# FFN regions of 292, 512 and 256 columns for all pairs but the first

## The chip, the cores and the metric

The kernel runs on the 8 cores of one Trainium2 chip. Each core takes 8 of the 64 batches and works alone; nothing is exchanged. The metric is the device time in microseconds of the slowest core.

## What is computed

Cut to what matters here (per batch, x is 64 x 1024):

```python
out = cond_net(x, cond)                 # four small modulated 1-D convolutions, 64 channels
base = out @ W_up.T                     # (64 x 1024) @ (1024 x 1024)
logits = out @ gate_w.T + expert_bias   # 4 experts, top 1
z = out @ lora_A.T                      # 4 x 8 low-rank values
delta = (z masked to the top expert) @ lora_B
result = x + base + delta
```

The last four lines are the FFN. For the chip its weights are one matrix of 1060 columns: 4 gate columns and 32 low-rank ones (GA = 36 together), then the 1024 columns of W_up.

## The kernel before

A core's 8 batches are 4 pairs. A pair is 128 rows (2 batches x 64 channels) in the FFN. The two batches of a pair (a = 0, 1) go through the convolutions apart from each other, and the engines follow orders that are written out by hand, one list for each engine; TensorE's is at lines 1364 to 1464. No loop or planner moves anything: each step waits on semaphores and then runs, and what stands behind it in the list waits too.

The steps of pair i on TensorE: `conv_h` (for pairs 2 and 3 `conv_h_middle` and `conv_h_outer`), `make_q`, `make_r`, `conv_y`, then `turn_y` (L1325), which transposes the convolution's result Y into the PSUM tile tB. ScalarE copies tB to YT (L491), VectorE subtracts that copy from tB for a second, low part of YT (L795). Then comes the FFN of the pair, `ffn(j, r, first, end)` (L1328 to L1341), with YT as the stationary operand (128 x 128) and the weights WT as the moving one.

The 1060 columns are split in three regions r, each with a PSUM tile of its own of 512 columns (f0B, f1B, f2B). A region takes 24 products: 8 blocks of the inner dimension x 3 combinations of high and low parts. Each product is one matmul as wide as the region. The table REG (L77) gives each region's first column and width: (0, 292), (292, 384), (676, 384). Region 0 holds the 36 gate and low-rank columns. When its 24 products are done, VectorE picks the expert (`route`, L812 to L829), `turn_z` (L1346) transposes the masked values, ScalarE copies them (L496), and `low_rank` (L1356) adds one matmul to each region. VectorE then adds x and writes the output tile (`add`, L831 to L839).

The order of TensorE from the FFN of pair 1 on is what the change meets. The FFN products are placed between the steps of the convolutions of the next pairs, so that TensorE has work while ScalarE and VectorE make the operands of the next step. The lines that the prediction's steps touch:

- L1414 to L1420: `ffn(1, 0, 0, 12)`, the products 0 to 15 of `ffn(1, 2)`, `make_q(3)`, `ffn(1, 1)`. `make_q(3)` (L1286) waits for `t_lo`, for `r_even` and for `r_odd`: the last two are counted up when the PSUM tile qrB has been read for pair 2, on ScalarE by the second copy of `r_from_psum(2, 1)` (L461), on VectorE by `r_odd_from_psum(2, 1)`.
- L1429 to L1437: `conv_h_middle(3, 1)` (L1248), `conv_h_outer(3, 0)`, `low_rank(1, 0)`, `low_rank(1, 1)`, `turn_y(2, 1)`, the products 16 to 23 of `ffn(1, 2)`, `low_rank(1, 2)`, `conv_h_outer(3, 1)` (L1257), `ffn(2, 0)`. `conv_h_outer(3, 1)` waits for `h_mid_out` (ScalarE's `h_middle(3, 1)`, L417); `ffn(2, 0)` for the low part of YT of pair 2.
- L1439 to L1447: `conv_y(3, 0)`, the products 0 to 7 of `ffn(2, 2)`, `turn_y(3, 0)`, the products 8 to 15 of `ffn(2, 2)`, the first 12 of `ffn(2, 1)`, `turn_z(2)`, `conv_y(3, 1)`. `turn_y(3, 0)` waits for `y_out` (VectorE's `y_from_psum(3, 0)`, L789); `turn_z(2)` for the end of `route(2)` (L829).
- L1448 to L1454: `low_rank(2, 0)`, the last 12 of `ffn(2, 1)`, `low_rank(2, 1)`, `turn_y(3, 1)`, the products 16 to 23 of `ffn(2, 2)`, `low_rank(2, 2)`, `ffn(3, 0)`. `ffn(3, 0)` waits for `yt_lo`, the low part of YT of pair 3.
- L1454 to L1464: pair 3, whose regions run in the order 0, 1, 2 with nothing of another pair between them.

SyncE issues all DMAs. It stores the rows of pairs 0 to 2 when all three regions have been added, and those of pair 3 in two parts (L346 to L349): all columns ahead of region 2, when regions 0 and 1 are added, and then those of region 2. The weights of each region are loaded and split into parts by REG, in time for pair 0; later pairs find all of WT in place.

Of the kernel before, what the change touches and what calls it, by code (L numbers as in the profile page):

```python
# [13 lines left out]
P = 128  # L14
# [6 lines left out]
def adaln_ffn_kernel(  # L21
# [35 lines left out]


    B, _, T = x.shape
    D = P  # L60
    ER = E * R
    PAIRS = B // 2
# [7 lines left out]
    GA = E + ER  # L70
# [4 lines left out]
    M = 6  # L75

    REG = [(0, GA + 2 * P), (GA + 2 * P, 3 * P), (GA + 5 * P, 3 * P)]  # L77

    H_FIRST, H_SECOND, Q_TAB, R_TAB, H_SUM, TABLES = 0, 1, 2, 4, 9, 10
    MIDDLE = 2  # L80
# [6 lines left out]
    with ctx:  # L87
# [151 lines left out]
        def upto(i, a):  # L239

            return 2 * i + a + 1
# [8 lines left out]
        def later(i, a):  # L250

            return 2 * i + a - 1
# [21 lines left out]
        def x_cols(i, a):  # L274
            return X[:, i % 2, a, N:3 * N + 2]
# [16 lines left out]
        def h_planes(a):  # L292
            return H[:, a, 0:OD].rearrange("p (g m) -> p g m", g=3)

        def ffn_part(part, r, c0, c1):
            n0, n = REG[r]
            return WT[:, part, c0:c1, n0:n0 + n]

        def ffn_raw(r, c0, c1):
            half, at, n = c0 // (CH // 2), c0 % (CH // 2), REG[r][1]  # L300
            return raw_slots[2 * r + half][:, at * n:(at + c1 - c0) * n].rearrange("p (c o) -> p c o", o=n)
# [6 lines left out]
        @block.sync  # L308
        def _(sp):
            def load_x(i):  # L310
                sp.dma_start(X[:, i % 2, :, N:3 * N + 2], x_pairs[i]).then_inc(x_landed[i % 2], 16)

            def load_ffn(r, half):
                sp.dma_start(ffn_raw(r, CH // 2 * half, CH // 2 * (half + 1)),
                             (ffn_w0, ffn_w1, ffn_w2)[r][:, CH // 2 * half:CH // 2 * (half + 1), :]
                             ).then_inc(l_ffn[2 * r + half], 16)

            sp.dma_start(mod[:], mods).then_inc(l_mod, 16)
            sp.dma_start(h_tab32, conv_tabs[:, 0:2, :].rearrange("p t o -> p (t o)")).then_inc(l_h_tab, 16)
            sp.dma_start(x_cols(0, 0), x_first[0]).then_inc(x0_landed[0], 16)  # L320
            sp.dma_start(wT[:], conv_in).then_inc(l_conv_in, 16)
            sp.dma_start(x_cols(0, 1), x_first[1]).then_inc(x0_landed[1], 16)
            sp.dma_start(q_tab32, conv_tabs[:, 2:4, :].rearrange("p t o -> p (t o)")).then_inc(l_q_tab, 16)
            sp.dma_start(edge_in[:], conv_edge).then_inc(l_edge, 16)
            sp.dma_start(v_tab[:], conv_tabs[:, 4:7, :]).then_inc(l_v_tab, 16)
            for half in range(2):
                load_ffn(0, half)
            load_x(1)
            for half in range(2):
                load_ffn(1, half)  # L330
            load_ffn(2, 0)
            sp.wait_ge(wt_lo[0], 2)
            load_ffn(2, 1)
            sp.wait_ge(wt_lo[0], 4)
            sp.dma_start(lb_raw, lora_b3).then_inc(l_lora, 16)
            sp.wait_ge(h_psum, upto(0, 1))
            load_x(2)
            sp.wait_ge(wt_lo[1], 4)
            sp.dma_start(XR, x_rows[0]).then_inc(xr_landed, 16)
            sp.wait_ge(xs_lo, later(1, 1))  # L340
            load_x(3)
            for i in range(1, PAIRS):
                sp.wait_ge(added, 3 * i)
                sp.dma_start(out_rows[i - 1], OUT[:, (i - 1) % 2, :]).then_inc(out_stored[(i - 1) % 2], 16)
                sp.dma_start(XR, x_rows[i]).then_inc(xr_landed, 16)
            cut = REG[2][0] - GA  # L346
            for n, cols in ((2, slice(0, cut)), (3, slice(cut, T))):
                sp.wait_ge(added, (PAIRS - 1) * 3 + n)
                sp.dma_start(out_rows[PAIRS - 1][:, cols], OUT[:, (PAIRS - 1) % 2, cols]).then_inc(out_stored[(PAIRS - 1) % 2], 16)  # L349
            last = (PAIRS - 1) % 2  # L350
            sp.wait_ge(out_stored[last], 16 * ((PAIRS - 1) // 2 + 2))
            sp.wait_ge(out_stored[1 - last], 16 * (PAIRS // 2))
# [34 lines left out]
        def _(act):  # L387
# [110 lines left out]
            def ffn_hi(r, half):  # L498
                act.wait_ge(l_ffn[2 * r + half], 16)
                c0, c1 = CH // 2 * half, CH // 2 * (half + 1)  # L500
                nc.scalar.activation(ffn_part(HI, r, c0, c1), ffn_raw(r, c0, c1), ACT.Copy).then_inc(wt_hi, 1)  # L501
# [184 lines left out]
        def _(dve):  # L686
# [111 lines left out]
            def ffn_lo(r, c0):  # L798
                dve.wait_ge(wt_hi, 2 * r + c0 // (CH // 2) + 1)
                nc.vector.tensor_tensor(ffn_part(LO, r, c0, c0 + 2), ffn_raw(r, c0, c0 + 2),  # L800
                                        ffn_part(HI, r, c0, c0 + 2).bitcast(F32), ALU.subtract).then_inc(wt_lo[r], 1)
# [29 lines left out]
            def add(j, r):  # L831
                dve.wait_ge(f_psum, 3 * j + r + 1)
                if r == 0:
                    dve.wait_ge(xr_landed, 16 * (j + 1))
                    if j >= 2:
                        dve.wait_ge(out_stored[j % 2], 16 * (j // 2))
                n0, n = REG[r]
                lo = max(n0, GA)
                nc.vector.tensor_tensor(OUT[:, j % 2, lo - GA:n0 + n - GA], fB[r][:, lo - n0:n],  # L839
                                        XR[:, lo - GA:n0 + n - GA], ALU.add).then_inc(added, 1)  # L840
# [236 lines left out]
            q_split(2, 1)  # L1077
            scale_t(3, 0)
            add(0, 0)
            yt_out(1, 1)  # L1080
            add(0, 1)
            add(0, 2)
            x_differences(3, 0)
            h_from_psum(2, 0)
# [51 lines left out]
        def _(pe):  # L1136
# [191 lines left out]
            def ffn(j, r, first_product, end):  # L1328
                if first_product == 0:
                    if j:  # L1330
                        pe.wait_ge(added, 3 * j - 2 + r)
                    pe.wait_ge(yt_lo, upto(j, 1))
                n0, n = REG[r]
                for k in range(first_product, end):
                    c, (w, m) = k // 3, PASS[k % 3]
                    if j == 0 and k % 6 == 0:
                        pe.wait_ge(wt_hi, 2 * r + k // (FP // 2) + 1)
                        pe.wait_ge(wt_lo[r], k // 6 + 1)
                    mm = pe.matmul(fB[r][:, 0:n], YT[:, j % 2, w, c, :], WT[:, m, c, n0:n0 + n], start=(k == 0), stop=(k == FP - 1))  # L1339
                if r == 0 and end == FP:  # L1340
                    mm.then_inc(z_psum, 1)  # L1341
# [7 lines left out]
            def low_rank(j, r):  # L1349
                if r == 0:  # L1350
                    if j == 0:
                        pe.wait_ge(bt_ready, 1)
                    pe.wait_ge(zt_ready, j + 1)
                n0, n = REG[r]
                lo = max(n0, GA)
                pe.matmul(fB[r][:, lo - n0:n], zT[:], BT[:, lo - GA:n0 + n - GA], start=False, stop=True,  # L1356
                          skip_group_check=True).then_inc(f_psum, 1)
# [25 lines left out]
            make_r(1)  # L1383
            conv_h(1, 1)
            ffn(0, 0, 0, 6)
            ffn(0, 2, 0, 6)
            ffn(0, 2, 6, 8)
            ffn(0, 2, 8, 12)
            ffn(0, 2, 12, 14)
# [18 lines left out]
            turn_y(1, 1)  # L1408
            conv_h_outer(2, 1)
            low_rank(0, 0)  # L1410
            low_rank(0, 1)
            low_rank(0, 2)
            make_r(2)
            ffn(1, 0, 0, 12)  # L1414
# [111 lines left out]
```

## Time and profile before

| what | value |
|---|---|
| time, median of 3 runs | 112.93 us (112.82 to 125.61) |
| the profiled execution's own time | 113.38 us |
| its span on the slowest core (core 5) | 111.6 us |
| spans of the eight cores | 110.2 to 111.6 us |
| mean granted TensorE clock | 1.000 (core 2: 0.997) |

The span runs from the first to the last instruction of a core; the time of the execution has 1.8 us more around it. In the rows, PE is TensorE's matmuls, PEld its weight loads, DVE VectorE, ACT ScalarE and SPq SyncE's queue. Each row of a timeline has a start and a length in us. Matmuls are pipelined: the record of one is longer than the distance to the next, so that the pace of a group is read from the start of the group to the start of the next one, over its count.

### The profile page before, as it was taken

Reading aid. Unit: us, or ns where it says so; the run is one execution under the profiler, and the core shown is the slowest. Engines: PE = TensorE matmul, PEld = TensorE weight load, DVE = VectorE, ACT = ScalarE, POOL = GpSimd, SP = SyncE. Lnnn points to the kernel's source line nnn. Section 1 sums busy time; section 2 is a strip of 40 time slices with the busy share of each in tenths; the row PEclk is TensorE's granted clock in tenths of the full one; section 3 lists DMA queues with packets and bytes.
Section 4 is the critical chain, followed back from the end, with each engine's and each line's share of the span. In section 5 each row is a group of like instructions: output and inputs, shape, how many; then the busy total and the mean of one; then the engine's idle time right before and its main releaser. Section 6 shows DMA issues by size and latency. Waiting matters only on the chain.

```text
span 111.6 us, 1968 instructions; the slowest of 8 cores (110.2 to 111.6 us)
## 1 busy us (share of the span) xinstructions
PE 106.7 (96%) x715; PEld 101.9 (91%) x715; DVE 81.3 (73%) x190; ACT 60.6 (54%) x113; POOL 3.7 (3%) x26
## 2 busy tenths in 40 slices
PE   6997999999999999999999999999999999999990
PEld 6876789998998999999999999999999999999980
DVE  3138899979769999999999995998997803512301
ACT  5149897989699494689248635596526130200000
POOL 5001000002000000000000000000000000000000
PEclk9999999999999999999999999999999999999999
DMA  3799999978600000280047000000007500084021
GB/s 84 109 267 285 296 308 315 328 189 261 206 9 6 0 0 0 28 349 0 6 151 210 15 0 6 0 0 0 3 0 214 157 10 0 0 225 151 18 106 70
DMA packets 4185, 12.23 MB, mean 110 GB/s; under 512 B 432, under 2 KB 1072, under 8 KB 4176
## 3 DMA queue, kind: packets, MB, share of 16 engines
q1 hardware_dynamic: 4176, 12.10, 36.2%
q8 instruction: 6, 0.10, 0.4%
q14 instruction: 3, 0.02, 0.1%
HBM read 10.00 MB, written 2.10 MB: 108 GB/s over the span
## 4 chain that ended last, share of the span: by engine, by line
PE 86%; DMA 5%; DVE 4%; SPq 1%; issue 1%; DVEq 0%
PE f2B L1339 15%; PE f1B L1339 15%; PE f0B L1339 12%; PE yB L1312 8%; DMA wT<-conv_in 5%; PE qrB L1298 5%; PE tB L1325 3%; PE f1B L1236 3%; PE yB L1236 3%; PE qrB L1286 3%; PE h1B L1312 2%; PE h0B L1312 2%; PE h1B L1207 2%; PE h1B L1273 1%; PE h0B L1273 1%; PE h1B L1257 1%
## 5 line engine op out<-in xcount | busy, mean ns | idle before, releaser
L1339 PE MATMUL f2B<-WT,YT 128*128 128x384 f32 x96 | 18.3, 340 | 0.0
L1339 PE MATMUL f1B<-WT,YT 128*128 128x384 f32 x96 | 17.9, 338 | 0.0
L1339 PEld LDWEIGHTS f1B<-WT,YT 128*128 128x128 f32 x96 | 16.5, 188 | 0.1
L1339 PEld LDWEIGHTS f2B<-WT,YT 128*128 128x128 f32 x96 | 16.4, 188 | 0.1
L1339 PE MATMUL f0B<-WT,YT 128*128 128x292 f32 x96 | 14.0, 298 | 0.0
L1339 PEld LDWEIGHTS f0B<-WT,YT 128*128 128x128 f32 x96 | 13.1, 188 | 0.4 <-issue 0.2
L1312 PE MATMUL yB<-G,RR 128*128 128x256 f32 x72 | 9.6, 282 | 0.0
L1312 PEld LDWEIGHTS yB<-G,RR 128*128 128x128 f32 x72 | 9.0, 189 | 0.0
L491 ACT ACTIVATE YT<-tB 128x512 fp32r<-128x512 f32 x8 | 4.7, 592 | 7.6 <-PE tB L1325 7.6
L789 DVE SCALAR_TENSOR_TENSOR Y<-yB,d_all,mid 128x510 f32<-128x510 f32 x6 | 4.5, 749 | 5.2 <-PE yB L1312 5.2
L450 ACT ACTIVATE G<-H 128x771 fp32r<-128x771 f32 x6 | 5.1, 850 | 3.9 <-DVE H L753 3.9
L795 DVE TENSOR_TENSOR YT<-tB,YT 128x512 fp32r<-128x512 f32 x8 | 5.5, 685 | 2.4 <-ACT YT L491 2.4
L800 DVE TENSOR_TENSOR WT<-stage,WT 128x584 fp32r<-128x584 f32 (+1 forms) x8 | 6.6, 856 | 0.0
L1140 PE MATMUL f2B<-warm 128*128 128x128 f32 x22 | 5.4, 436 | 1.1 <-DVE warm L702 1.1
L496 ACT ACTIVATE zT<-tB 96x128 fp32r<-96x128 f32 x4 | 1.1, 272 | 9.7 <-PE tB L1346 9.5
L1298 PE MATMUL qrB<-Q,stat 128*128 128x256 f32 x45 | 6.1, 287 | 0.0
L1140 PEld LDWEIGHTS f2B<-warm 128*128 128x128 f32 x22 | 4.8, 329 | 1.1 <-DVE warm L702 1.1
L758 DVE TENSOR_TENSOR G<-H,G 128x771 fp32r<-128x771 f32 x6 | 5.7, 953 | 0.0
L782 DVE TENSOR_TENSOR RR<-R,RR 128x768 fp32r<-128x768 f32 x6 | 5.7, 951 | 0.0
L1298 PEld LDWEIGHTS qrB<-Q,stat 128*128 128x128 f32 x45 | 5.5, 189 | 0.1
L403 ACT ACTIVATE XS<-X,s 128x768 fp32r<-128x768 f32 x4 | 3.7, 929 | 3.2 <-DVE X L721 3.2
L501 ACT ACTIVATE WT<-stage 128x1168 fp32r<-128x1168 f32 (+1 forms) x4 | 5.3, 1331 | 0.0
(189 smaller groups left out, 200.7 us busy)
## 6 DMA issues: line engine op xcount, KB each, us to landing
rows<-x SPq DMA_DIRECT2D x4, 512.0 KB, 5.0
X<-x_pairs SPq DMA_DIRECT2D x3, 514.0 KB, 6.9
rows<-ffn_w SPq DMA_DIRECT2D x2, 768.0 KB, 13.9
stage<-ffn_w SPq DMA_DIRECT2D x2, 768.0 KB, 11.1
out<-rows SPq DMA_DIRECT2D x3, 512.0 KB, 3.7
stage<-ffn_w SPq DMA_DIRECT2D x2, 584.0 KB, 9.2
X<-x_first SPq DMA_DIRECT2D x2, 257.0 KB, 5.9
stage<-lora_b SPq DMA_DIRECT2D x1, 384.0 KB, 6.0
```

What stands on the lines that cost most here:

```text
L450: nc.scalar.activation(G[:, a, HI, :, 0:N + 1], h_planes(a), ACT.Copy).then_inc(h_hi, 1)
L491: nc.scalar.activation(YT[:, i % 2, HI, :, C * a:C * a + C], tB[:, :].rearrange("p (c o) -> p c o", o=C), ACT.Copy).then_inc(yt_hi, 1)
L501: nc.scalar.activation(ffn_part(HI, r, c0, c1), ffn_raw(r, c0, c1), ACT.Copy).then_inc(wt_hi, 1)
L758: nc.vector.tensor_tensor(G[:, a, LO, :, 0:N + 1], h_planes(a), G[:, a, HI, :, 0:N + 1].bitcast(F32), ALU.subtract).then_inc(h_lo, 1)
L782: nc.vector.tensor_tensor(RR[:, a, LO, :], R32[:, a, :], RR[:, a, HI, :].bitcast(F32), ALU.subtract).then_inc(r_lo, 1)
L795: nc.vector.tensor_tensor(yt[:, LO, :, :], tB[:, :].rearrange("p (c o) -> p c o", o=C), yt[:, HI, :, :].bitcast(F32), ALU.subtract).then_i ...
L800: nc.vector.tensor_tensor(ffn_part(LO, r, c0, c0 + 2), ffn_raw(r, c0, c0 + 2), ffn_part(HI, r, c0, c0 + 2).bitcast(F32), ALU.subtract).the ...
L1140: pe.matmul(bank[:, 0:P], warm[:], warm[:], start=True, stop=True)
L1236: mm = pe.matmul(y0B[a][:, N * f:N * f + N], R32[:, a, P * (3 - t):P * (4 - t)], h, start=(t == 0), stop=(t == 3))
L1298: mm = pe.matmul(dst[:, :, C * r:C * r + 2 * C], stat[:, w, R_TAB + t, :], Q[:, :, m, :].rearrange("p a (j f c) -> p f a j c", f=2, c=C)[: ...
L1312: mm = pe.matmul(dst, RR[:, a, w, P * taps[t]:P * taps[t] + P], G[:, a, m, g, t:t + N], start=(n == 0 and t == 0), stop=(n == 2 and t == 1))
L1339: mm = pe.matmul(fB[r][:, 0:n], YT[:, j % 2, w, c, :], WT[:, m, c, n0:n0 + n], start=(k == 0), stop=(k == FP - 1))
```

## The change

A second table, REG_LATER, holds regions of 292, 512 and 256 columns: region 1 takes 128 columns over from region 2. Pair 0 goes by REG as before, pairs 1 to 3 by REG_LATER, in `ffn`, `low_rank` and `add`. The place at which the last pair's output is parted follows the new table (column 768 instead of 640). The orders of all engines, the waits and the counts of the products stay as they are.

```diff
     REG = [(0, GA + 2 * P), (GA + 2 * P, 3 * P), (GA + 5 * P, 3 * P)]
+    REG_LATER = [(0, GA + 2 * P), (GA + 2 * P, 4 * P), (GA + 6 * P, 2 * P)]
...
+        def region(j, r):
+            return REG_LATER[r] if j else REG[r]
...
-            cut = REG[2][0] - GA
+            cut = region(PAIRS - 1, 2)[0] - GA
...
# in add(j, r), ffn(j, r, first_product, end) and low_rank(j, r):
-                n0, n = REG[r]
+                n0, n = region(j, r)
```

## Rows read from the trace of the kernel before

**Rows 1.** The page: busy time (us, share of span, instructions) and granted clock in 40 slices.
```profile
PE 106.7 (96%) x715; PEld 101.9 (91%) x715; DVE 81.3 (73%) x190; ACT 60.6 (54%) x113; POOL 3.7 (3%) x26
...
PEclk9999999999999999999999999999999999999999
```

**Rows 2.** The page's chain of waits: share of the span by engine.
```profile
PE 86%; DMA 5%; DVE 4%; SPq 1%; issue 1%; DVEq 0%
```

**Rows 3.** Timeline, 54 to 112 us, TensorE (start, us, engine line, out<-in, count).
```profile
57.99 2.94 PE L1339 MATMUL f2B<-WT,YT 128*128 128x384 f32 x16
...
60.77 1.21 PE L1286 MATMUL qrB<-TT,stat 128*128 128x384 f32 x6
...
61.82 4.33 PE L1339 MATMUL f1B<-WT,YT 128*128 128x384 f32 x24
...
68.51 1.77 PE L1339 MATMUL f0B<-WT,YT 128*128 128x292 f32 x12
...
70.11 0.60 PE L1325 MATMUL tB<-ident,Y 128*128 128x128 f32 x4
...
78.12 0.87 PE L1257 MATMUL h1B<-XS,stat 128*128 128x256 f32 x6
...
78.83 3.40 PE L1339 MATMUL f0B<-WT,YT 128*128 128x292 f32 x24
...
89.55 0.27 PE L1346 MATMUL tB<-ident,zm 128*96 128x128 f32 x1
```

**Rows 4.** Timeline, 74.2 to 75.4 us: a wait that ends late.
```profile
73.55 1.02 DVE L713 SCALAR_TENSOR_TENSOR XS<-X,s,XS 128x768 fp32r<-128x768 f32 x1
...
74.48 0.27 PE L1346 MATMUL tB<-ident,zm 128*96 128x128 f32 x1
...
74.63 0.62 PE L1248 MATMUL h1B<-XS,stat 128*128 128x256 f32 x3
...
75.08 0.51 PE L1257 MATMUL h0B<-XS,stat 128*128 128x256 f32 x3
```

**Rows 5.** Timeline, 54 to 112 us, ScalarE ahead of make_q(3).
```profile
59.73 0.47 ACT L461 ACTIVATE R<-qrB,E 64x256 f32<-64x256 f32 x1
```

**Rows 6.** Timeline, 54 to 112 us, ahead of conv_h_outer(3, 1) and ffn(2, 0).
```profile
77.30 0.47 ACT L417 ACTIVATE h_mid<-h1B,b0d 128x256 f32<-128x256 f32 x1
77.56 0.69 DVE L795 TENSOR_TENSOR YT<-tB,YT 128x512 fp32r<-128x512 f32 x1
```

**Rows 7.** Timeline, 54 to 112 us, around turn_y(3, 0) and route(2).
```profile
84.43 0.75 DVE L789 SCALAR_TENSOR_TENSOR Y<-yB,d_all,mid 128x510 f32<-128x510 f32 x1 [0.84 <-PE yB L1312]
...
85.64 0.60 PE L1325 MATMUL tB<-ident,Y 128*128 128x128 f32 x4
...
88.85 0.19 DVE L829 TENSOR_TENSOR zm<-zm 128x32 fp32r<-128x32 f32 x1
```

**Rows 8.** Timeline, 94.1 to 112 us, from turn_y(3, 1) to region 0.
```profile
94.19 0.60 PE L1325 MATMUL tB<-ident,Y 128*128 128x128 f32 x4
...
95.46 0.69 DVE L795 TENSOR_TENSOR YT<-tB,YT 128x512 fp32r<-128x512 f32 x1 [2.37 <-ACT YT L491]
...
96.02 0.34 PE L1356 MATMUL f2B<-BT,zT 96*128 96x384 f32 x1
...
96.29 3.44 PE L1339 MATMUL f0B<-WT,YT 128*128 128x292 f32 x24
...
99.57 2.24 PE L1339 MATMUL f1B<-WT,YT 128*128 128x384 f32 x12
```

**Rows 9.** The output: additions by tile (min/median/max ns), the last one, DMA issues (KB, us).
```profile
L839 DVE TENSOR_TENSOR rows<-f0B,rows x4: 415/416/425, 54.7 to 104.2; 128x256 f32<-128x256 f32 x4
...
108.71 0.56 DVE L839 TENSOR_TENSOR rows<-f2B,rows 128x384 f32<-128x384 f32 x1 [3.63 <-PE f2B L1356]
...
out<-rows SPq DMA_DIRECT2D x1, 320.0 KB, 2.2
out<-rows SPq DMA_DIRECT2D x1, 192.0 KB, 1.9
```

More of the change, by code:

```diff
@@ L1332, in ffn @@
                     pe.wait_ge(yt_lo, upto(j, 1))
-                n0, n = REG[r]
+                n0, n = region(j, r)
                 for k in range(first_product, end):
@@ L1353, in low_rank @@
                     pe.wait_ge(zt_ready, j + 1)
-                n0, n = REG[r]
+                n0, n = region(j, r)
                 lo = max(n0, GA)
```

## The prediction

> **What bounds the kernel now.** I read the page first. TensorE is busy 96% of the span, VectorE 73%, ScalarE 54%, and the granted clock stays in its top tenth from end to end [rows 1], that is the level of 2.4 GHz. The chain of waits gives TensorE 86% of the span and other engines almost nothing [rows 2]. So the time is TensorE's own stream, and whatever lengthens it or stops it counts in full. The next view is the timeline of TensorE with all that its waits hang on, since the change moves work between groups of this stream whose order is fixed.
>
> **The pace of matmuls by width.** Sixteen products of 384 columns run from 57.99 to 60.77: 173.8 ns each. Twelve of 292 run from 68.51 to 70.11: 133.3 ns. Six of 256 run from 78.12 to 78.83: 118.3 ns [rows 3]. At 2.4 GHz the columns alone would take 160.0, 121.7 and 106.7 ns, so there are 12 to 14 ns on top. The line through the 384 and 256 rows has 0.434 ns a column, 55.5 ns for 128 columns. No row of 512 exists. By the line a matmul of 512 takes 229.3 ns. From below: 213.3 for the columns plus the least extra, 11.6, is 224.9. From above: the six matmuls of 384 columns of `make_q(3)` take 1.05 us, 175 ns each [rows 3], which with 118.3 gives a slope of 0.443 and 231.7 for 512. I take 229.3, since its two rows are of this very operation or of the same pace.
>
> **The volume of work.** For each of pairs 1 to 3, 24 products and one low-rank matmul of region 1 gain 55.5 ns each and as many of region 2 lose 55.5: the sum is 0. With the two bounds it is 72 x (-4.4) = -0.3 us to 72 x 2.4 = +0.2 us. Nothing is won or lost in the volume. What is left is where the work stands: region 2 is cover at places where TensorE would otherwise wait, and this cover shrinks by a third. Region 1 grows at other places, and what it gives there is of use only where something waited, which is nowhere.
>
> **What a late operand costs.** One place shows it. `conv_h_middle(3, 1)` stands behind VectorE's L713, which ends at 74.57. Its first matmul is recorded at 74.63, but the three take until 75.08, 0.45 us where 3 x 0.118 = 0.35 is their pace, because the weight load could not run ahead [rows 4]. The first counts as starting at 75.08 - 0.354 = 74.73, 0.16 us after the release. A second place is `ffn(3, 0)`: VectorE's L795 ends at 96.15; 24 products at 133.3 ns back from 99.57 start at 96.37, 0.22 us after it [rows 8]. So an operand must be ready 0.16 us ahead of a step with its late wait on the weight load alone, and 0.22 us where several semaphores are waited for. The bare release, 74.57 to 74.63, is 0.06; that is the lower bound for a lag, 0.22 the upper.
>
> **Stall B, make_q(3).** The 16 products of `ffn(1, 2)` ahead of it shrink by 16 x 55.5 = 0.89 us. Nothing before them changes. ScalarE's second copy out of qrB ends at 59.73 + 0.47 = 60.20 [rows 5], `make_q(3)` starts at 60.77 [rows 3]: 0.57 us of slack. This copy hangs on `make_r(2)`, ahead of the products, so it does not come earlier. New slack 0.57 - 0.89 = -0.32; with the lag of 0.22 (three semaphores) TensorE stands still for 0.54 us (bounds 0.38 and 0.54).
>
> **Stall C, conv_h_outer(3, 1).** ScalarE's L417 ends at 77.77 [rows 6], the matmul starts at 78.12 [rows 3]: slack 0.35. Eight products less 0.44; the two low-rank matmuls on the way cancel. -0.09, with a lag of 0.16: 0.25 us (0.15 to 0.31). Behind it `ffn(2, 0)` waits for L795, which ends at 78.25 [rows 6], and started at 78.83 [rows 3]. It now starts at 78.83 - 0.44 + 0.25 = 78.64, still 0.39 after it, more than the 0.22 needed: no stall.
>
> **Stall D, turn_y(3, 0).** VectorE's L789 ends at 84.43 + 0.75 = 85.18, the transposes start at 85.64 [rows 7]: slack 0.46. It sat idle 0.84 us until `conv_y(3, 0)` was done, so it comes no earlier. 0.46 - 0.44 = 0.02; with 0.16: 0.14 us (0.04 to 0.20). `turn_z(2)`, further on, moves by -0.89 + 0.14 + 12 x 0.0555 = -0.08 us; its operand is ready at 89.04 [rows 7] and it stood at 89.55 [rows 3], so 0.43 us remain.
>
> **Stall A, ffn(3, 0).** `turn_y(3, 1)` starts at 94.19, L795 behind it ends at 96.15, through ScalarE, with VectorE idle for 2.37 us ahead of it [rows 8]. So the path from the transposes to region 0 is a latency of 96.37 - 94.19 = 2.18 us, whatever stands between. Today eight products and a low-rank matmul of 384 columns stand there, and TensorE already waits: the low-rank matmul at 96.02 and its 0.174 would let region 0 start at 96.19, so 0.18 us is lost. The nine matmuls shrink by 9 x 55.5 = 0.50 us, and all of it is added to the wait: +0.50.
>
> Sum of the stalls: 0.54 + 0.25 + 0.14 + 0.50 = 1.43 us (bounds 0.38 + 0.15 + 0.04 + 0.50 = 1.07 and 0.54 + 0.31 + 0.20 + 0.50 = 1.55). They follow each other on one engine and each is followed by work that hangs on TensorE itself, so they add.
>
> **The end.** The last addition reads 256 columns instead of 384: 416 ns in the rows of f0B against the 558 ns (0.56) of the last one: -0.14 us. The last store is 128 KB instead of 192. One of 320 KB takes 2.2 us from issue to landing and the one of 192 KB 1.9 [rows 9]; half of the difference for 64 KB is -0.15 (bounds 0 and -0.30). The store before it grows to 384 KB and is issued later: it starts about 0.13 us of longer addition after region 1, and region 2 then takes only 25 x 0.118 = 2.96 us. It lands by the same slope within 2.4 us of its issue, ahead of the last one's transfer. XR and the other additions have 3 us or more to spare in pair 3.
>
> **Sum.** +1.43 - 0.14 - 0.15 = +1.14 us, by bounds 1.07 - 0.3 - 0.14 - 0.30 = +0.3 to 1.55 + 0.2 - 0.14 = +1.6. The profiled execution took 113.38, so it would take 114.5. It stood 0.45 above the median of 112.93, so I forecast 114.1 us, 1.0% slower, between 113.2 and 114.5 by the bounds.
>
> **Rivals.** First, the waits do not bite: the operands come as much earlier as the cover shrinks, and only the end's gain is left, 112.93 - 0.29 = 112.6 us. For it speaks that three of the four places have slack today (0.57, 0.35 and 0.46). Against it, each operand hangs on a step of TensorE ahead of the shrunk cover, or on an engine idle until that step. It decides once the stalls add less than 0.29 us. Chance 0.09.
>
> Second, a weight load can't run ahead under a matmul of 512 columns as it does under 384, and each of the 72 pays what a late load pays: 0.45 - 0.35 = 0.10 us [rows 4], 72 x 0.10 = +7.2, 121.3 us. The place is region 1 of pairs 1 to 3. It reaches +2% (2.26 us) from (2.26 - 1.14) / 72 = 16 ns a matmul. For it: the extra over the columns grows from 11.6 to 13.8 ns with the width. Against: 2 ns in 128 columns is far from 16. Chance 0.04.
>
> Third, wide matmuls overlap and cost less than their columns. If 512 took what 384 takes, region 1 would cost 72 x 55.5 = 4.0 us less: 114.1 - 4.0 = 110.1 us. The rows speak against it: from 256 to 384 the pace rises by slightly more than the columns [rows 3]. The Trainium skill (TensorE: Matmul & The Clock Gate, section Back-to-back issue gap) gives about 131 ns per matmul of 512 columns for a sustained stream of loads and matmuls; by it the estimate would be 72 x (229 - 131) = 7 us less. The trace disagrees with that figure already at 384 columns, with 173.8 ns. Chance 0.02.
>
> **How the numbers follow.** The forecast with its own range has 0.85; the rivals 0.09, 0.04 and 0.02. The range of 8 in 10 reaches from the bounds of the forecast towards the first rival and leaves 0.3 above for a median that shifts: 112.9 to 114.8. About 2% is what a measurement of this kernel tells from no change: 110.7 to 115.2. The forecast and the first rival lie inside, the third is faster, the second slower, with 0.01 of the forecast's own tail: faster 0.02, same 0.93, slower 0.05.
>
> **What would show it.** In the profile after: the products of f1B for pairs 1 to 3 at 229 ns and those of f2B at 118; `make_q(3)` 0.35 us earlier than now (60.77 - 0.89 + 0.54) in a gap that the chain gives to ScalarE; 0.25 us of gap ahead of `conv_h_outer(3, 1)`, 0.14 ahead of `turn_y(3, 0)`, 0.68 in all between the low-rank matmul of f2B and region 0 of pair 3; the last addition at 0.42 us. A pace of 512 off 225 to 232 ns, an operand that comes earlier, or another step that waits, would make it wrong.

## The result and the profile after

The changed kernel takes 114.29 us (median of 5 runs) against 113.21 for the kernel before (median of 5): a ratio of 1.0098, with a 95% interval of 1.0064 to 1.0131. The forecast was 114.1 us, 1.0% slower, inside 112.9 to 114.8.

In some executions a single core's span is 2 to 5 us longer than the others', in the three that were profiled (one each of fill_b, thin_b and thin_a) by 2.0 to 2.9 us ahead of the FFN of pair 1; the comparisons leave most of these out, but where many runs of a kernel were such ones (fill_b, fill_b_again, thin_a) its time stays wide and high.

The page of the slowest core (core 3, span 112.4 us), busy time and the chain of waits:

```profile
PE 107.0 (95%) x715; PEld 98.8 (88%) x715; DVE 81.6 (73%) x190; ACT 60.7 (54%) x113; POOL 3.9 (3%) x26
...
PE 78%; DVE 11%; DMA 5%; issue 2%; SPq 1%; ACT 1%; DVEq 0%
```

TensorE's busy share is down by a point only, but its share of the chain fell from 86% [rows 2] to 78% and VectorE's rose from 4% to 11%: another engine now holds TensorE up somewhere. The shares don't say for how long. The chain leaves TensorE at `make_q(3)` and follows VectorE's own work back from 59.67 to 51.13 us, 8.5 us or 7.6% of the span, though TensorE itself stood still for only 0.50 us there. Where and how long it waits is in the timeline. First the stretch around `make_q(3)` (now L1290), which shows the pace as well:

```profile
57.57 2.06 PE L1343 MATMUL f2B<-WT,YT 128*128 128x256 f32 x16
...
59.24 0.42 DVE L747 SCALAR_TENSOR_TENSOR TT<-t_const,E,TT 128x192 fp32r<-128x192 f32 x1
59.32 0.47 ACT L465 ACTIVATE R<-qrB,E 64x256 f32<-64x256 f32 x1
...
59.85 1.00 PEld L1290 LDWEIGHTS qrB<-TT,stat 128*128 128x128 f32 x6 [0.43 <-DVE TT L747]
59.88 1.29 PE L1290 MATMUL qrB<-TT,stat 128*128 128x384 f32 x6 [0.25 <-DVE TT L747]
...
61.01 5.71 PE L1343 MATMUL f1B<-WT,YT 128*128 128x512 f32 x24
...
66.55 0.87 PE L1316 MATMUL h0B<-G,RR 128*128 128x256 f32 x6
```

Sixteen products of 256 columns and whatever waits ahead of `make_q(3)` take 59.88 - 57.57 = 2.31 us where 16 x 0.1183 = 1.89. With the late weight load inside the group, 61.01 - 57.57 = 3.44 less 1.89 and 1.05 leaves 0.50 us of standing still. ScalarE's copy ends at 59.79, the six matmuls count as started at 61.01 - 1.05 = 59.96, 0.17 behind it. The row and the chain name VectorE's L747, which ends at 59.66, as what released them. The distances speak for ScalarE: on the 32 cores of the change, change_again, pair1_only and thin_b (the last three are described below) the first weight load starts 0.067 to 0.069 us after the end of ScalarE's copy, but 0.187 to 0.203 us after VectorE's. The 24 products of 512 columns take 5.54 us, 231 ns each, where 384 took 173.8 [rows 3].

The same view, at `conv_h_outer(3, 1)` and at `turn_y(3, 0)`:

```profile
77.86 0.47 ACT L421 ACTIVATE h_mid<-h1B,b0d 128x256 f32<-128x256 f32 x1
...
78.09 0.28 PE L1360 MATMUL f2B<-BT,zT 96*128 96x256 f32 x1
...
78.38 0.97 PE L1261 MATMUL h1B<-XS,stat 128*128 128x256 f32 x6
...
79.19 3.41 PE L1343 MATMUL f0B<-WT,YT 128*128 128x292 f32 x24
...
84.60 1.12 PE L1343 MATMUL f2B<-WT,YT 128*128 128x256 f32 x8
...
84.81 0.75 DVE L793 SCALAR_TENSOR_TENSOR Y<-yB,d_all,mid 128x510 f32<-128x510 f32 x1 [0.66 <-PE yB L1316]
...
85.61 0.66 PE L1329 MATMUL tB<-ident,Y 128*128 128x128 f32 x4
...
86.02 1.20 PE L1343 MATMUL f2B<-WT,YT 128*128 128x256 f32 x8
```

From 78.09 to 79.19 stand one low-rank matmul (0.118) and six of 256 columns (0.71): 1.10 - 0.83 = 0.27 us of gap. From 84.60 to 86.02 stand eight products (0.95) and four transposes (0.35): 1.42 - 1.30 = 0.12 us.

From `turn_y(3, 1)` to region 0 of pair 3, the same view:

```profile
95.19 0.60 PE L1329 MATMUL tB<-ident,Y 128*128 128x128 f32 x4
...
96.46 0.69 DVE L799 TENSOR_TENSOR YT<-tB,YT 128x512 fp32r<-128x512 f32 x1 [3.12 <-ACT YT L495]
...
96.58 0.28 PE L1360 MATMUL f2B<-BT,zT 96*128 96x256 f32 x1
...
97.30 3.47 PE L1343 MATMUL f0B<-WT,YT 128*128 128x292 f32 x24 [0.44 <-DVE YT L799]
...
100.60 2.94 PE L1343 MATMUL f1B<-WT,YT 128*128 128x512 f32 x12
```

From 96.58 to 100.60 stand 0.118 of low-rank matmul and 3.20 of region 0: 0.70 us of gap, where 0.18 stood before. From the transposes to the effective start of region 0 it is 100.60 - 3.20 - 95.19 = 2.21 us, against 2.18 [rows 8]: the latency stayed and its cover shrank.

The end, from the last region on, and the last two stores:

```profile
106.62 3.01 PE L1343 MATMUL f2B<-WT,YT 128*128 128x256 f32 x24
...
109.47 0.28 PE L1360 MATMUL f2B<-BT,zT 96*128 96x256 f32 x1
109.78 0.42 DVE L843 TENSOR_TENSOR rows<-f2B,rows 128x256 f32<-128x256 f32 x1 [2.18 <-PE f2B L1360]
```
```profile
out<-rows SPq DMA_DIRECT2D x1, 384.0 KB, 2.4
out<-rows SPq DMA_DIRECT2D x1, 128.0 KB, 1.8
```

The last addition is at 0.42 us, from 0.56 [rows 9].

**The measure of the experiments.** What stands ahead of the FFN of pair 1 varies between cores (54.97 to 56.38 us in the profile before). The rest does not: from the start of region 0 of pair 1 to the start of the last matmul, TensorE's stream is 51.92 to 51.96 us on the eight cores before and 53.47 to 53.57 after, and in no kernel of the table do the cores of the profiled execution differ by more than 0.10 us. So each experiment is read twice, by its ratio and by this stream (median of eight cores), with the end from the last matmul's start to the start of the core's last instruction, 0.05 us ahead of the span's end. "Stream + end" is the sum.

| kernel | stream, us | end, us | stream + end against before | ratio [95%] |
|---|---|---|---|---|
| before | 51.95 | 3.19 | | |
| the change | 53.51 | 2.93 | +1.30 | 1.0098 [1.0064, 1.0131] |
| pair1_only | 52.75 | 3.33 | +0.94 | 1.0061 [1.0026, 1.0096] |
| pair2_only | 52.60 | 3.20 | +0.66 | 1.0064 [1.0031, 1.0096] |
| pair3_only | 52.06 | 2.88 | -0.20 | 0.9986 [0.9956, 1.0016] |
| fill_b | 52.99 | 2.93 | +0.78 | 1.0153 [1.0097, 1.0210] |
| fill_b_again | 53.00 | 2.87 | +0.73 | 1.0129 [1.0061, 1.0197] |
| change_again | 53.48 | 2.89 | +1.23 | 1.0114 [1.0062, 1.0166] |
| cover_restored | 52.13 | 2.93 | -0.08 | 0.9998 [0.9977, 1.0018] |
| mirror | 52.29 | 3.74 | +0.89 | 1.0067 [1.0051, 1.0083] |
| before_early_turn | 51.81 | 3.20 | -0.13 | 1.0001 [0.9970, 1.0033] |
| pair3_early_turn | 51.91 | 2.86 | -0.37 | 0.9963 [0.9942, 0.9984] |
| thin_b | 52.46 | 3.19 | +0.51 | 1.0046 [1.0020, 1.0073] |
| thin_a | 52.49 | 3.26 | +0.61 | 1.0105 [1.0026, 1.0184] |

### The profile page after: what moved, and what is told of

Same layout as the page of the kernel before. It is cut to its first block, busy times and chain, and to the rows that moved or that the text cites. A ratio compares the mean times of both kernels' runs of the same rounds, so it can differ in the third digit from the quotient of the medians.

```text
span 112.4 us, 1968 instructions; the slowest of 8 cores (111.7 to 112.4 us)
## 1 busy us (share of the span) xinstructions
PE 107.0 (95%) x715; PEld 98.8 (88%) x715; DVE 81.6 (73%) x190; ACT 60.7 (54%) x113; POOL 3.9 (3%) x26
## 4 chain that ended last, share of the span: by engine, by line
PE 78%; DVE 11%; DMA 5%; issue 2%; SPq 1%; ACT 1%; DVEq 0%
PE f1B L1343 19%; PE f0B L1343 10%; PE f2B L1343 8%; PE yB L1316 8%; DMA wT<-conv_in 5%; PE f1B L1240 3%; PE qrB L1302 3%; PE yB L1240 3%; PE qrB L1290 3%; PE tB L1329 3%; PE h1B L1316 2%; PE h0B L1316 2%; PE h1B L1211 2%; PE h0B L1277 1%; PE h1B L1277 1%
## 5 line engine op out<-in xcount | busy, mean ns | idle before, releaser
L1343 PE MATMUL f1B<-WT,YT 128*128 128x512 f32 (+1 forms) x96 | 22.0, 380 | 0.0
L1343 PEld LDWEIGHTS f1B<-WT,YT 128*128 128x128 f32 x96 | 17.3, 188 | 2.8
L1343 PE MATMUL f2B<-WT,YT 128*128 128x256 f32 (+1 forms) x96 | 14.2, 297 | 0.0
L1343 PEld LDWEIGHTS f2B<-WT,YT 128*128 128x128 f32 x96 | 13.1, 188 | 0.0
L793 DVE SCALAR_TENSOR_TENSOR Y<-yB,d_all,mid 128x510 f32<-128x510 f32 x6 | 4.5, 749 | 6.4 <-PE yB L1316 6.4
L799 DVE TENSOR_TENSOR YT<-tB,YT 128x512 fp32r<-128x512 f32 x8 | 5.5, 686 | 3.1 <-ACT YT L495 3.1
L484 ACT ACTIVATE mid<-h0B,y_fix,d_all 128x512 f32<-128x512 f32 x3 | 2.3, 781 | 6.1 <-PE h0B L1316 6.1
```

The lines of the kernel that those rows point to most:

```text
L793: nc.vector.scalar_tensor_tensor(Y[:, a, 1:S - 1], yB[:, 1:S - 1], d_all[:, 3, 2 * i + a:2 * i + a + 1], mid[:, 1:S - 1], ALU.mult, ALU.ad ...
L799: nc.vector.tensor_tensor(yt[:, LO, :, :], tB[:, :].rearrange("p (c o) -> p c o", o=C), yt[:, HI, :, :].bitcast(F32), ALU.subtract).then_i ...
```

## The experiments

The theory is that of the prediction: the matmuls' volume is unchanged, and what is lost is cover ahead of four waits. The rival is that the wide matmuls themselves cost the time, alike in each pair.

**One pair at a time.** In each of the three kernels the new widths hold for one pair only:

```diff
-            return REG_LATER[r] if j else REG[r]
+            return REG_LATER[r] if j == 1 else REG[r]   # pair1_only; 2 and 3 in the others
```

pair1_only: 

> The wide region 1 and narrow region 2 for pair 1 alone. Theory (shrunk cover): the two stalls of pair 1 and nothing else, 0.49 us ahead of make_q(3) and 0.28 us ahead of conv_h_outer(3, 1) as the trace of the change shows them, plus 24 x 1.6 ns of pace = 0.04: +0.8 us against before (ratio 1.007). Rival (the wide matmuls themselves cost it, alike in the three pairs): the change's +1.08 plus the end's 0.29, over three pairs: +0.46 us (1.004), and no gap at these two places.

pair2_only: 

> The new regions for pair 2 alone. Theory: 0.12 us ahead of turn_y(3, 0) and 0.50 us more ahead of region 0 of pair 3, plus 0.04 of pace: +0.66 us (1.006). Rival (cost per wide matmul): +0.46 us (1.004) and no new gap there.

pair3_only: 

> The new regions for pair 3 alone. Theory: nothing of another pair stands inside this pair's FFN, so no cover is lost; only the end's gain of 0.28 us less 0.04 of pace: -0.25 us (0.998), faster than before. Rival (cost per wide matmul): +0.46 - 0.29 = +0.17 us (1.0015).

The streams are longer by 0.81, 0.65 and 0.11 us. Their sum, 1.56 before rounding, is the change's (53.51 - 51.95). The two pairs whose FFN covers other steps carry nearly all of it. Of pair 3's 0.11, 0.055 is only that the last matmul starts one low-rank matmul of 128 more columns later and is shorter itself by as much; the rest is pace. The ratios of pairs 1 and 2, 1.0061 and 1.0064, lie at the theory's 1.007 and 1.006, but their intervals take in the rival's 1.004 too; the streams do not (the rival has +0.46 for each). The ratio of pair3_only is not told from 1.

**Cover taken from the kernel before, with its own widths.** thin_b puts five products of 384 columns behind `make_q(3)`, thin_a three ahead of `turn_y(3, 1)`; no matmul of 512 columns runs in either:

```diff
# thin_b
-            ffn(1, 2, 8, 12)
-            ffn(1, 2, 12, 14)
-            ffn(1, 2, 14, 16)
+            ffn(1, 2, 8, 11)
             make_q(3)
+            ffn(1, 2, 11, 16)
# thin_a
+            ffn(2, 2, 16, 19)
             turn_y(3, 1)
-            ffn(2, 2, 16, 24)
+            ffn(2, 2, 19, 24)
```

thin_b: 

> The kernel before with its own widths, but five products of region 2 of pair 1 (5 x 174 = 0.87 us, the change's 0.89) moved from ahead of make_q(3) to behind it. The same matmuls run, none of 512 columns. Theory (shrunk cover): a gap of 0.49 us ahead of make_q(3), as the change has it, and TensorE's stream from the FFN of pair 1 to the last matmul longer by 0.49 us (ratio 1.004, at the edge of what the times resolve). Rival (the gap belongs to the new widths): no gap, stream unchanged.

thin_a: 

> The kernel before with its own widths, but three products of region 2 of pair 2 (0.52 us, the change's 0.50) moved from behind turn_y(3, 1) to ahead of it. Theory (a fixed latency from turn_y(3, 1) to region 0 of pair 3): that latency stays 2.18 us, the gap grows from 0.18 to 0.70 us and the stream by 0.52 us (1.005). Rival (the gap belongs to the new widths or to a busy VectorE): it stays at 0.18.

thin_b, timeline of core 4, the eleven products, `make_q(3)` and the five behind it:

```profile
58.03 2.06 PE L1339 MATMUL f2B<-WT,YT 128*128 128x384 f32 x11
...
60.34 1.29 PE L1286 MATMUL qrB<-TT,stat 128*128 128x384 f32 x6 [0.25 <-DVE TT L743]
...
61.47 1.04 PE L1339 MATMUL f2B<-WT,YT 128*128 128x384 f32 x5
```

61.47 - 58.03 = 3.44 us, less 11 x 0.1738 and 1.05: a gap of 0.48 us, as in the change. The stream is longer by 0.51 and the ratio is 1.0046. thin_a, timeline of core 0, from the transposes to the end of region 0:

```profile
92.19 0.86 PE L1339 MATMUL f1B<-WT,YT 128*128 128x384 f32 x4
...
93.59 0.60 PE L1325 MATMUL tB<-ident,Y 128*128 128x128 f32 x4
...
94.86 0.69 DVE L795 TENSOR_TENSOR YT<-tB,YT 128x512 fp32r<-128x512 f32 x1 [2.90 <-ACT YT L491]
94.91 0.34 PE L1356 MATMUL f2B<-BT,zT 96*128 96x384 f32 x1
...
95.70 3.48 PE L1339 MATMUL f0B<-WT,YT 128*128 128x292 f32 x24 [0.46 <-DVE YT L795]
```

From 94.91 to 99.01 less 0.174 and 3.20 is a gap of 0.73 us (0.18 before), and the latency from the transposes is 99.01 - 3.20 - 93.59 = 2.22 us. VectorE sat idle 2.90 us ahead of L795, so it was not busy with something else. The stream is longer by 0.54. The ratio of 1.0105 has too wide an interval (1.0026 to 1.0184) to say more than that it takes in the 1.005 expected. Shrunk cover alone makes both stalls; the new widths are not needed for them. This settles it against the rival at these two places.

**Cover given back.** fill_b puts four products of region 1 ahead of `make_q(3)`; cover_restored deals all products of pairs 1 and 2 out so that each stretch of cover is as long as before:

```diff
# fill_b, on the change
+            ffn(1, 1, 0, 4)
             make_q(3)
-            ffn(1, 1, 0, 12)
+            ffn(1, 1, 4, 12)
# cover_restored, on the change: products of region 2 as 12 | 12 in pairs 1 and 2,
# ffn(1, 1, 0, 6) ahead of make_q(3), ffn(2, 1) as 15 | 9
-            ffn(2, 2, 0, 8)
+            ffn(2, 2, 0, 12)
             turn_y(3, 0)
...
-            ffn(2, 1, 0, 12)
+            ffn(2, 1, 0, 15)
```

fill_b: 

> The change with four products of region 1 of pair 1 (4 x 231 = 0.92 us) moved from behind make_q(3) to ahead of it, so that the cover there is what it was before. Theory: the gap of 0.49 us ahead of make_q(3) is gone and the others stay: +1.08 - 0.49 = +0.6 us against before (1.005). Rival (cost per wide matmul): the order doesn't matter, +1.1 us (1.010).

cover_restored: 

> The change with its products dealt out anew so that each stretch of cover has the length it had before: pair 1 region 2 as 12 and 12 products (was 16 and 8) with six of region 1 ahead of make_q(3); pair 2 region 2 as 12 ahead of turn_y(3, 0) and 12 ahead of region 0 of pair 3, region 1 as 15 and 9. Theory (shrunk cover): all four added stalls go, the 0.18 us ahead of region 0 of pair 3 stays as before, and 0.28 of the end less 0.12 of pace is left: -0.16 us against before (0.9985). Rival (cost per wide matmul): about +1.1 us as the change (1.010), since the same matmuls run.

cover_restored, timeline of core 1 around `make_q(3)`:

```profile
57.42 1.57 PE L1343 MATMUL f2B<-WT,YT 128*128 128x256 f32 x12
...
58.83 1.54 PE L1343 MATMUL f1B<-WT,YT 128*128 128x512 f32 x6
...
60.22 1.20 PE L1290 MATMUL qrB<-TT,stat 128*128 128x384 f32 x6
...
61.26 2.01 PE L1343 MATMUL f1B<-WT,YT 128*128 128x512 f32 x8
```

Twelve narrow products take 1.41 us, six wide ones 1.39, and `make_q(3)` its 1.04 with no gap behind it. The stream is 1.38 us shorter than the change's and 0.18 above the kernel before; 0.055 of that is the last matmul's start, 0.12 the pace of the wide products. With the end's gain the whole comes to -0.08, and the ratio is 0.9998, not told from 1 nor from the 0.9985 expected. The same wide matmuls run as in the change, so they do not cost its 1%.

fill_b took the gap away and shortened the stream by 0.52 us against the change, on all eight cores. Its ratio, though, was 1.0153, so it was run again beside the change:

fill_b_again: 

> The same kernel as fill_b, whose timed runs came out at 1.0153 with a wide interval while TensorE's stream from the FFN of pair 1 to the last matmul was 0.52 us shorter than the change's on all eight cores. Theory (shrunk cover): beside the change on one chip it is 0.5 us faster, about 1.005 to 1.006 of before; what fill_b showed above that stood ahead of the FFN of pair 1 and does not repeat. Rival (moving the products has a cost that the stream does not show): again about 1.015.

change_again: 

> The change itself, beside fill_b_again on one chip. Both theories: about 1.010 of before, +1.1 us. Read against it: fill_b_again is 0.5 us below (shrunk cover) or 0.6 us above (a hidden cost of the order).

fill_b_again, timeline of core 7:

```profile
58.13 2.04 PE L1343 MATMUL f2B<-WT,YT 128*128 128x256 f32 x16
...
59.87 0.47 ACT L465 ACTIVATE R<-qrB,E 64x256 f32<-64x256 f32 x1
...
60.01 1.09 PE L1343 MATMUL f1B<-WT,YT 128*128 128x512 f32 x4
...
60.94 1.21 PE L1290 MATMUL qrB<-TT,stat 128*128 128x384 f32 x6
...
61.98 0.85 PE L1343 MATMUL f1B<-WT,YT 128*128 128x512 f32 x3
```

The copy ends at 60.34, 0.60 us ahead of `make_q(3)`, which takes 1.04. Stream + end is 0.50 us below change_again. The ratio was 1.0129 against 1.0114, with wide intervals that overlap: by its time fill_b is not faster, and the expectation of 1.005 was missed twice. Taking in each run the span of the median core instead of the slowest, and the mean over the runs, fill_b_again has 111.62 us, change_again 111.89 and the kernel before, on the same chip, 110.93: 0.27 us gained of the 0.50. The rest stands in the part ahead, whose instructions are the same in the three kernels, but whose length (this span less the stream and end of the profiled execution) comes out at 55.8, 55.5 and 55.8 us. Why it differs, and whether it was chance that so many runs of fill_b had a core held up, stays open. So for `make_q(3)` the stream shows that the stall goes; that the kernel's time gains by it is not shown by fill_b.

**The widths exchanged.**

```diff
-    REG_LATER = [(0, GA + 2 * P), (GA + 2 * P, 4 * P), (GA + 6 * P, 2 * P)]
+    REG_LATER = [(0, GA + 2 * P), (GA + 2 * P, 2 * P), (GA + 4 * P, 4 * P)]
```

mirror: 

> The widths of the change exchanged for pairs 1 to 3: 292, 256 and 512. Region 2 now covers more and region 1 less. Theory: no gap ahead of make_q(3), conv_h_outer(3, 1), turn_y(3, 0); the 0.18 us ahead of region 0 of pair 3 goes; the 12 products of region 1 ahead of turn_z(3) shrink by 0.67 us against a slack of 0.33 less a lag of 0.16: +0.5 us there; the end is longer by 0.29 and the pace by 0.12: together about +0.7 us (1.006). Rival (cost per wide matmul): 1.37 + 0.29 = +1.7 us (1.015).

The gaps ahead of `make_q(3)`, `conv_h_outer(3, 1)`, `turn_y(3, 0)` and region 0 of pair 3 are gone, and a new one is where region 1 was cover, ahead of `turn_z(3)` (timeline of core 3):

```profile
99.30 1.58 PE L1343 MATMUL f1B<-WT,YT 128*128 128x256 f32 x12
...
101.11 0.31 PE L1350 MATMUL tB<-ident,zm 128*96 128x128 f32 x1 [0.22 <-DVE zm L833]
...
101.17 1.66 PE L1343 MATMUL f1B<-WT,YT 128*128 128x256 f32 x12
...
102.68 0.28 PE L1360 MATMUL f0B<-BT,zT 96*128 96x256 f32 x1
```

From 99.30 to 102.68 the 24 products take 2.84 and `turn_z(3)` between them 0.12 (as before, where 24 x 0.1738 and 0.12 made 4.29): 0.42 us of gap, for 0.5 expected. The stream is 0.34 longer and the end 0.55, more than the 0.29 expected: the last addition is 0.69 us and the last store lands 2.24 us after its issue instead of 1.89. Stream + end is +0.89 us for about +0.7 expected, and the miss is the end's. The ratio of 1.0067 is near the theory's 1.006 and clear of the rival's 1.015.

**The gap that was there before, and the best version.** In both, `turn_y(3, 1)` is put two products and a low-rank matmul earlier:

```diff
-            ffn(2, 1, 12, 24)
-            low_rank(2, 1)
+            ffn(2, 1, 12, 22)
             turn_y(3, 1)
+            ffn(2, 1, 22, 24)
+            low_rank(2, 1)
```

before_early_turn: 

> The kernel before with turn_y(3, 1) moved two products and low_rank(2, 1) earlier (0.52 us more cover behind it). Theory (a fixed latency of 2.18 us from turn_y(3, 1) to region 0 of pair 3): the 0.18 us that is lost there before goes: -0.18 us (0.9985). Rival (that gap is no wait for the operand but part of the switch of regions): 0.

pair3_early_turn: 

> The new regions for pair 3 alone, and turn_y(3, 1) two products and a low-rank matmul earlier. Theory: the gains add, -0.25 - 0.18 = -0.43 us against before (0.996). Rival (cost per wide matmul): +0.17 us or, with the early transposes, 0.

pair3_early_turn, timeline of core 7:

```profile
93.96 0.60 PE L1329 MATMUL tB<-ident,Y 128*128 128x128 f32 x4
...
95.23 0.69 DVE L799 TENSOR_TENSOR YT<-tB,YT 128x512 fp32r<-128x512 f32 x1 [1.84 <-ACT YT L495]
...
96.34 0.34 PE L1360 MATMUL f2B<-BT,zT 96*128 96x384 f32 x1
...
96.52 3.39 PE L1343 MATMUL f0B<-WT,YT 128*128 128x292 f32 x24
...
99.75 1.56 PE L1343 MATMUL f1B<-WT,YT 128*128 128x512 f32 x6
```

From 96.34 to 99.75 less 0.174 and 3.20 leaves 0.04 us, where 0.18 stood. On the kernel before the stream is 0.14 shorter; the ratio of 1.0001 is too wide to show it. Together with the new widths for pair 3 alone, which lose no cover and shorten the end, the kernel takes 0.9963 of the time before (0.9942 to 0.9984), the only one of the table whose interval lies wholly below 1. Of its two parts neither is told from 1 by its own ratio.

## Why the prediction was right

By its own steps, with what was measured (core 3, and the streams):

- The pace. 229.3 ns were taken for 512 columns, 231 measured, inside 224.9 to 231.7. Over 75 matmuls of region 1 this makes +0.12 us, where the sum had 0: a small miss of size.
- Stall B, `make_q(3)`: 0.54 forecast, 0.50 measured; the lag behind the late operand was 0.17 us and not the 0.22 taken from `ffn(3, 0)`. thin_b makes the same gap without the new widths. One sign missed: the gap was to be one that the chain gives to ScalarE, and the chain gives it to VectorE (L747). The weight load's fixed distance of 0.07 us from ScalarE's copy, shown above, says that the operand was the right one; VectorE's is ready only 0.13 us earlier.
- Stall C, `conv_h_outer(3, 1)`: 0.25, measured 0.27. Stall D, `turn_y(3, 0)`: 0.14, measured 0.12. Both were read, not isolated by an experiment of their own; they go in cover_restored.
- Stall A, `ffn(3, 0)`: +0.50, measured 0.70 - 0.18 = +0.52, with the latency of 2.18 us kept at 2.21. thin_a shows it alone.
- No further step waits: the same streams follow from the four gaps, the pace and the last matmul's start: 1.41 + 0.12 + 0.055 = 1.58 for 1.56.
- The end: -0.29 forecast. The addition gave 0.13 (557 to 425 ns, median of the cores). The last store took 1.89 us from issue to landing before (1.87 to 1.95 on the eight cores) and 1.82 after (1.74 to 2.11), 0.07 less and not 0.15: -0.20 us. In pair3_early_turn, with the same two stores, it took 1.75 us (1.74 to 1.77 on the eight cores), 0.14 less; so the slope taken from 320 and 192 KB held there, and what made some cores slower in the change (2.00 and 2.11 us on two of them) is not shown. The store of 384 KB was forecast to land within 2.4 us and ahead of the last one's transfer. It took 2.39 to 2.72 us, and on three cores it landed 0.03 to 0.12 us after the last one was issued, among them the two slowest.

The terms as measured make 1.41 + 0.12 - 0.20 = +1.33 us against +1.14 forecast. The two misses, of the pace and of the end, are 0.1 us each and lie on the same side, so they do not cancel. The times show +1.08 us (114.29 - 113.21) and cannot tell the two sums apart: the ratio's interval of 0.64 to 1.31 per cent of 113.2 is 0.7 to 1.5 us. The mechanism and the four stalls are borne out by the stream; that the time itself stands within 0.2 us of the 114.1 forecast is in part luck, as the kernel before also moved from the 112.93 that the forecast started from to 113.21.

The first rival (operands come earlier with the cover) fell: from the start of the FFN of pair 1 to the end of ScalarE's copy it was 3.82 us before and 3.82 after. The other three operands keep their distance too, each from the TensorE step that it hangs on: 3.15 us (median of the cores) from `conv_h_middle(3, 1)` to the end of L417 (now L421), 3.11 from `conv_y(3, 0)` to the end of L789 (now L793) and 1.96 from `turn_y(3, 1)` to the end of L795 (now L799), each the same before and after. The second (0.10 us a wide matmul) and the third (wide matmuls for less than their columns) fell with 231 ns; the Trainium skill's figure of about 131 ns (TensorE: Matmul & The Clock Gate, section Back-to-back issue gap) is not met by this stream of loads and matmuls.

## What to carry to other kernels

A split of equal volume over fewer or more columns per matmul is free only where nothing stands between its pieces: when pieces of work are cover in a hand-written order, count for each wait behind them how long the cover is in time, not in products, and deal the products out anew when their width changes. The slack at a wait is the distance from the operand's end to the step's start, less some 0.16 to 0.22 us for release and weight load. And where only the end gains from narrow pieces, give them to the last pair alone: pair3_only gained 0.20 us by stream + end, which its ratio of 0.9986 (0.9956 to 1.0016) is too coarse to show by itself.

## What the runs showed of the hardware

A matmul of 512 columns in a stream with a weight load each takes 231 ns, one of 256 takes 118, at a mean granted clock of 1.000: 0.44 ns for each column between them, a little over the 0.417 of 2.4 GHz.

The granted clock of a single core can fall early in the kernel. Busy times and granted clock of core 7 in fill_b (columns: stretch, its length, then PE, PEld, DVE, ACT and POOL with their counts, granted clock, DMA share, GB/s):

```profile
5.00:10.00 5.00, 3.51 (x31) 2.49 (x30) 2.02 (x6) 2.10 (x5) 0.00 (x0) 1.00 0.98 280
10.00:15.00 5.00, 4.42 (x16) 3.28 (x16) 3.16 (x18) 4.54 (x12) 0.38 (x1) 0.66 0.97 303
15.00:20.00 5.00, 4.77 (x36) 4.33 (x35) 4.11 (x17) 2.85 (x7) 0.00 (x0) 1.00 1.01 333
```

TensorE was busy for 3.51 of the 5 us from 5 to 10, and from 10 to 15 the granted clock has a mean of 0.66, so part of that stretch ran at the level of 1.2 GHz; eight matmuls of L1211 took 3.25 us there, where 1.82 stands in the chain of the kernel before, 1.4 of the 2.0 us by which this core was late at the FFN of pair 1. On core 0 of the same execution TensorE was busy 4.46 us from 5 to 10 and the clock stayed at 1.00. Core 7 ended with a span of 113.7 us, the others with 111.1 to 112.1. Nothing in the change touches this part.
